# The sorted expert stage of an audio tower with its token stage two pairs ahead, its roots on ScalarE, and four buffers for normalised rows

## The chip, the cores and the metric

The kernel runs on one core of a Trainium2 chip. The metric is the device time of one execution in microseconds (us), the median of several runs. Engines are called PE (TensorE), DVE (VectorE), ACT (ScalarE), POOL (GpSimd) and SP (SyncE, which here only issues transfers). In the profile PEld is the weight load that goes with a matmul.

## The reference, cut to what matters

The tower takes 16 clips of 750 frames and makes of each 746 tokens with 128 features. Five layers follow (a convolution, a delta-rule attention, an expert-choice layer, a cross attention with a linear layer, an expert layer). The change lies in the last stage: the end of the cross attention and the last layer.

```
h = h + layer_norm(o + (o @ Wl.T + bl), ln3_g, ln3_b)        # o: normalised rows of the cross attention
x = (h - mean(h)) / sqrt(var(h) + 1e-5)                       # rows of 128
logits = x @ gate_w + gate_b                                  # 8 experts
topk_vals, topk_idx = top_k(logits, 2); weights = softmax(topk_vals)
y = relu(x @ w1[e] + b1[e]) @ w2[e] + b2[e]                   # for both experts e of a token
h = h + sum over the two experts of weights * y
```

## The kernel before, in words

`tail_phase` does this last stage. The 16 clips go in 8 pairs. A clip is 6 chunks of 128 tokens (the last has 106 rows). A pair passes through two parts.

**The front of a pair** finds where each token goes. ACT writes the normalised rows `ol` (`norm_out`). PE turns them (`turn_o`), ACT copies the result, PE multiplies by the linear layer (`lin`), DVE adds up and takes statistics (`linear_sum`, `variance`), POOL takes the root of the variance (`root`, an operation with power -0.5), DVE normalises and adds to `h` (`norm_sum`), takes statistics again, POOL takes a second root, and DVE writes the normalised rows `xl` (`norm_tokens`). PE turns `xl` (`turn_x`), computes the gate's logits (`logits`), DVE picks the two experts (`rank`), ACT takes an exponential for the weights (`gate`), PE sums counts over all tokens of the pair (`places`), and DVE makes of them the row of each token in a list sorted by expert (`places`, which writes `place` and counts up `placed`). At the end PE adds the experts' second biases (`wT`, `bias`).

**The experts of a pair** work on that sorted list. POOL writes each chunk of `xl` twice into the DRAM tensor `sorted_x` with an indirect DMA (`send`, 24 of them for a pair, line 1920). SP loads groups of four tiles of 128 rows (`tiles_in`, line 1869), three groups ahead. PE turns a group (`tiles`, line 2305), ACT copies it and copies each tile's own first weights (`own_weights`, line 2169), PE multiplies two tiles (`hidden`, line 2320), ACT applies bias and relu (line 2213), PE multiplies by the second weights (`output`, line 2335), ACT copies the group's result (line 2223), SP stores it to `sorted_y` (line 1888). There are 31 tiles: 8 groups, 16 steps of `hidden` and `output`. Later POOL fetches the rows back with 24 indirect DMAs (`fetch`, line 1928) and DVE adds them, weighted, to `h` (`combine`).

The order of the work on PE and ACT is written out by `TailPlan`. Both engines walk through one list. In it the front of pair p + 1 is cut into 15 items, and one of them is put behind each of the first 15 `hidden` steps of pair p. `places` is the eleventh item. DVE's order is a loop: the whole front of pair p + 1, then `combine` of pair p - 1. POOL's loop is: `shift` (adds `b3n` to `h`), the four roots of the next pair with the fetches of pair p - 1 between them, and then `send` of pair p + 1, which waits for `placed`. SP can load the first tiles of a pair only when all of its sends have landed. All engines work through their queues in order and meet at semaphores.

## Time and profile before

| what | value |
|---|---|
| median of 3 runs | 2692.08 us (2681.56 to 2692.51) |
| the profiled execution | 2691.26 us |
| its span in the profile | 2689.4 us |
| busy: PE, PEld, DVE, ACT, POOL | 71%, 60%, 52%, 43%, 41% of the span |
| last stage | from 1645 us of the span to its end |

The span is the time from the first to the last instruction of the profiled execution; 1.9 us of its time lie outside. Busy shares are means over stages that have different limits, so they say little about the last stage. Times in the rows below are microseconds from the start of the span, and a duration is that of one instruction or of several alike that follow each other.

### The profile page before, as it was taken

The numbers are of one execution on the slowest core, as the hardware profiler recorded it, in microseconds if no ns is written. First come the engines' busy times: TensorE is split into PE (matmuls) and PEld (weight loads), VectorE is DVE, ScalarE is ACT, GpSimd is POOL, SyncE is SP. The second block draws the span as 40 slices with busy tenths as digits, with TensorE's granted clock in tenths as the row PEclk, the third lists the DMA queues.
The fourth block names the chain that finished last, engine by engine and source line by source line (L and its number), as shares of the span: only waits on it lengthen the run. The fifth ranks groups of instructions, "written<-read, shape, count | busy, mean of one in ns | idle before, by whom it ended". The sixth has DMA issues, their size and how long they took to land. (4 is left out here: it accounts for less than half of the span.)

```text
span 2689.4 us, 51146 instructions
## 1 busy us (share of the span) xinstructions
PE 1910.4 (71%) x18818; PEld 1621.1 (60%) x18818; DVE 1411.2 (52%) x3536; ACT 1148.4 (43%) x3124; POOL 1110.4 (41%) x1051
## 2 busy tenths in 40 slices
PE   7699999986388588699999995375555566555542
PEld 6588877875277577577777774264554556445441
DVE  4846556547255355679899996252332424333200
ACT  4434333325245355356666663154343434434231
POOL 0012112100632633067777773425545445554533
PEclk9699999997578789899999997596766766676666
DMA  8001000002110110000000002112222222222222
GB/s 190 4 6 14 10 13 11 5 22 80 45 26 23 41 28 23 1 3 3 3 3 3 3 3 63 35 51 59 71 63 80 55 64 65 70 77 57 74 69 64
DMA packets 172598, 106.18 MB, mean 39 GB/s; under 512 B 60457, under 2 KB 160233, under 8 KB 171977
## 3 DMA queue, kind: packets, MB, share of 16 engines
q1 hardware_dynamic: 148040, 66.23, 9.7%
q0 software_dynamic: 24320, 36.73, 5.2%
q8 instruction: 156, 2.56, 0.4%
q14 instruction: 82, 0.66, 0.1%
HBM read 55.79 MB, written 46.92 MB: 38 GB/s over the span
## 5 line engine op out<-in xcount | busy, mean ns | idle before, releaser
L1920 POOL DMA_INDIRECT sorted_x<-t_xl,t_place x192 | 207.7, 1082 | 188.6 <-DVE t_place L2082 132.5
L1694 PE MATMUL banks<-qT,w 64*64 64x128 f32 x4608 | 272.2, 271 | 14.8 <-DVE eb L1597 12.2
L2335 PE MATMUL banks<-w,w 128*128 x992 | 191.0, 346 | 117.4 <-ACT w L2213 59.1
L1702 PE MATMUL banks<-eb,w 64*64 64x128 f32 x4608 | 272.4, 271 | 0.7 <-DVE eb L1597 0.7
L1694 PEld LDWEIGHTS banks<-qT,w 64*64 64x64 f32 x4608 | 249.2, 133 | 29.7 <-DVE eb L1597 16.9
L1928 POOL DMA_INDIRECT t_yg<-sorted_y,t_place x192 | 207.1, 1078 | 119.7 <-issue 64.6
L2335 PEld LDWEIGHTS banks<-w,w 128*128 128x128 f32 x992 | 163.5, 243 | 145.6 <-issue 144.7
L1702 PEld LDWEIGHTS banks<-eb,w 64*64 64x64 f32 x4608 | 249.2, 133 | 1.3 <-DVE eb L1597 1.1
L1237 POOL DMA_INDIRECT xg<-xs,rowu x184 | 177.8, 966 | 156.8 <-PE banks L1388 97.3
L1662 POOL TENSOR_TENSOR t<-eb 128x768 f32<-128x768 f32 x96 | 175.6, 1830 | 135.8 <-ACT eb L1642 125.1
L2320 PE MATMUL banks<-w,t_w_own 128*128 128x128 f32 x992 | 178.3, 338 | 57.4 <-ACT t_w_own L2169 51.3
L1597 DVE TENSOR_TENSOR eb<-eb,rd 128x1536 f32<-128x1536 f32 x96 | 211.6, 2204 | 1.6 <-ACT rd L1651 1.6
L2213 ACT ACTIVATE w<-banks,t_b 128x128 f32<-128x128 f32 x496 | 140.9, 368 | 152.9 <-remote 127.9
L2320 PEld LDWEIGHTS banks<-w,t_w_own 128*128 128x128 f32 x992 | 165.8, 252 | 61.9 <-issue 61.8
L1666 POOL TENSOR_TENSOR t<-t 128x384 f32<-128x384 f32 x96 | 180.9, 1885 | 7.5
L1593 DVE TENSOR_REDUCE nm<-banks 128x128 bf16<-128x1536 f32 x96 | 167.6, 1746 | 11.2 <-PE banks L1694 11.2
L2305 PE MATMUL banks<-ident,t_xs 128*128 128x128 f32 x248 | 55.2, 362 | 144.5 <-DMA t_xs<-sorted_x 144.5
L1642 ACT ACTIVATE eb<-banks 128x512 f32<-128x512 f32 x288 | 150.4, 598 | 1.1
L1903 POOL TENSOR_TENSOR t_rstd<-t_nv,t_minus_half 128x6 f32<-128x6 f32 x32 | 43.1, 1347 | 234.9 <-DVE t_nv L1995 234.8
L1183 DVE SCALAR_TENSOR_TENSOR x_yl<-banks,gates,x_yh 128x128 fp32r<-128x128 f32 x184 | 52.0, 344 | 165.5 <-ACT x_yh L1329 165.1
L1191 DVE TENSOR_SCALAR x_sel<-iota,place 128x748 fp32r<-128x748 f32 x184 | 102.8, 608 | 55.5 <-remote 44.6
L2305 PEld LDWEIGHTS banks<-ident,t_xs 128*128 128x128 f32 x248 | 36.0, 180 | 158.4 <-DMA t_xs<-sorted_x 158.2
(331 smaller groups left out, 4555.4 us busy)
## 6 DMA issues: line engine op xcount, KB each, us to landing
t_xs<-sorted_x SPq DMA_DIRECT2D x56, 256.0 KB
sorted_y<-t_ys SPq DMA_DIRECT2D x56, 256.0 KB
out<-h SPq DMA_DIRECT2D x16, 320.0 KB
sorted_x<-t_zero SPq DMA_DIRECT2D x2, 1984.0 KB, 12.3
xs<-r_xl SPq DMA_DIRECT2D x16, 192.0 KB, 2.9
sorted_x<-t_xl,t_place POOLq DMA_INDIRECT x192
t_yg<-sorted_y,t_place POOLq DMA_INDIRECT x192
h<-in_xT SPq DMA_DIRECT2D x4, 750.0 KB, 21.1
```

The costliest lines, as they stand in the source:

```text
L1237: nc.gpsimd.indirect_dma_start(out=xg[:, 4 * g + j, :], out_offset=None, in_=k.xs, in_offset=bass.IndirectOffsetOnAxis(ap=rowu[:, col:col ...
L1593: nc.vector.tensor_reduce(nm[:, n % 2, :], lbanks(n).rearrange("p v t -> p t v"), AX_X, ALU.max, negate=True).then_inc(m_ready, 1)
L1597: nc.vector.tensor_tensor(eb[:, w % 4], eb[:, w % 4], rd[:, w % 2, None, :].to_broadcast([P, FR, P]), ALU.mult).then_inc(w_ready, 1)
L1642: nc.scalar.activation(eb[:, e % 4, s * FB:(s + 1) * FB], lbanks(e)[:, s * FB:(s + 1) * FB], ACT.Exp).then_inc(e_ready, 1)
L1662: nc.gpsimd.tensor_tensor(t1[:], e[:, 0:6], e[:, 6:12], ALU.add).then_inc(tree, 1)
L1666: nc.gpsimd.tensor_tensor(t2[:], t1[:, 0:3], t1[:, 3:6], ALU.add).then_inc(tree, 1)
L1694: last = nc.tensor.matmul(lbanks(n)[place(n, hd), v, :], k.Kt[half(hd), v, :], qT[half(hd), n // NC % 2, (n % NC) * P:(n % NC + 1) * P], s ...
L1702: last = nc.tensor.matmul(k.ps[half(hd), 6, 0:P], k.Vd[place(a, hd), v, half(hd)], eb[place(a, hd), a % 4, v, :], start=(v == 0), stop=(v ...
L1920: nc.gpsimd.indirect_dma_start(out=k.sorted_x[p % 2], in_=xl[0:n, m, :], in_offset=None, out_offset=bass.IndirectOffsetOnAxis(ap=place[0:n ...
L1928: nc.gpsimd.indirect_dma_start(out=yg[0:n, j, m, :], out_offset=None, in_=k.sorted_y[p % 2], in_offset=bass.IndirectOffsetOnAxis(ap=place[ ...
L2320: last = nc.tensor.matmul(k.ps[:, 4 + x % 2, (2 * j + f) * P:(2 * j + f + 1) * P], w1_own[:, x % 2, j, f * P:(f + 1) * P], xsT[:, x // 2 % ...
L2335: last = nc.tensor.matmul(k.ps[:, 6 + G % 2, None, at:at + C], hid[:, x % 2, j, f, :], w2[:, f, bass.ds(e, 1), :], start=(f == 0), stop=(f ...
```

## The change

The front of a pair is now two pairs ahead of its experts: the list on PE and ACT begins with the fronts of pairs 0 and 1, and the front of pair p + 2 is spread over the 16 steps of pair p. It has 21 items instead of 15, since the roots and `norm_out` are items of their own; `places` is the sixteenth and comes behind the thirteenth `hidden` step instead of the eleventh. The last two pairs have no front beside them. The roots move from POOL to ACT, as a logarithm and an exponential with factor -0.5. The rows `xl` have four buffers (one is the memory of `video`), and `place`, `gt`, `ids` and `b1` have four instead of three, so that a send and the rows of a later pair don't meet. POOL's loop is now: `send` of pair p + 1, all 24 fetches of pair p - 1, `shift`. `weigh` of a pair's second clip comes behind `places` on DVE. The results of pair p - 2 are stored in pair p. What isn't shown is that `p % 3` became `p % 4` in the readers of the four small buffers.

```diff
-    FRONT = (("turn_o", 0), ("lin", 0), ("turn_o", 1), ("lin", 1), ("turn_x", 0), ("logits", 0), ("turn_x", 1),
-             ("logits", 1), ("gate", 0), ("gate", 1), ("places", 0), ("wT", 0), ("bias", 0), ("wT", 1), ("bias", 1))
+    FRONT = (("turn_o", 0), ("lin", 0), ("root0", 0), ("turn_o", 1), ("lin", 1), ("root1", 0), ("turn_x", 0),
+             ("root0", 1), ("logits", 0), ("norm", 2), ("root1", 1), ("turn_x", 1), ("gate", 0), ("norm", 3),
+             ("logits", 1), ("places", 0), ("gate", 1), ("wT", 0), ("bias", 0), ("wT", 1), ("bias", 1))
...
-        return [(kind, 2 * p + q) for kind, q in self.FRONT]
+        return [(kind, 2 * p + q) for kind, q in self.FRONT if 2 * p + q < B]
...
-        out, ahead = [], self.front(p + 1) if p + 1 < PAIRS else []
+        out, ahead = [], self.front(p + 2) if p + 2 < PAIRS else []
...
-            out += ahead[s:s + 1]
+            out += ahead[s * len(ahead) // steps:(s + 1) * len(ahead) // steps]
...
-        out = self.front(0)
+        out = self.front(0) + self.front(1)
...
-        xl = sb("t_xl", [P, 2 * NC, C])
+        xl = [sb(f"t_xl{x}", [P, NC, C]) for x in range(3)] + [k.video]
...
-        gt = sb("t_gt", [P, 3, 2, 2 * NC])
+        gt = sb("t_gt", [P, 4, 2, 2 * NC])
...
-        minus_half = sb("t_minus_half", [P, NC])
+        root = sb("t_root", [P, NC])
...
-        place = sb("t_place", [P, 3, 2, 2 * NC], U32)
+        place = sb("t_place", [P, 4, 2, 2 * NC], U32)
...
-                        sp.wait_ge(sent, SENT * (p + 1))
+                        sp.wait_ge(sent[p % 2], SENT * (p // 2 + 1))
...
-                    if p and g == GROUPS - 4:
+                    if p >= 2 and g == GROUPS // 2:
                         for q in range(2):
-                            result(2 * (p - 1) + q)
-                for q in range(2):
-                    result(2 * (PAIRS - 1) + q)
+                            result(2 * (p - 2) + q)
+                for b in range(B - 4, B):
...
-                def root(b, w):
-                    pool.wait_ge(varied, 2 * b + w + 1)
-                    nc.gpsimd.tensor_tensor(rstd[:, w, :], nv[:, 1, :], minus_half[:], ALU.pow).then_inc(rooted, 1)
-
...
-                                out=k.sorted_x[p % 2], in_=xl[0:n, m, :], in_offset=None,
-                                out_offset=bass.IndirectOffsetOnAxis(ap=place[0:n, p % 3, j, m:m + 1], axis=0),
-                            ).then_inc(sent, 16)
+                                out=k.sorted_x[p % 2], in_=xl[2 * (p % 2) + m // NC][0:n, m % NC, :], in_offset=None,
+                                out_offset=bass.IndirectOffsetOnAxis(ap=place[0:n, p % 4, j, m:m + 1], axis=0),
+                            ).then_inc(sent[p % 2], 16)
...
-                nc.gpsimd.memset(minus_half[:], -0.5).then_inc(made, 1)
-                pool.wait_ge(made, 5)
+                pool.wait_ge(made, 4)
                 every = [(m, j) for m in range(2 * NC) for j in range(2)]
-                for p in range(-1, PAIRS):
-                    ahead, behind = p + 1 < PAIRS, p >= 1
-                    if ahead:
-                        shift(2 * (p + 1))
-                        shift(2 * (p + 1) + 1)
-                        root(2 * (p + 1), 0)
-                    if behind:
+                for b in range(6):
+                    shift(b)
+                pool.wait_ge(blank, 32)
+                send(0)
+                for p in range(PAIRS):
+                    if p + 1 < PAIRS:
+                        send(p + 1)
+                    if p >= 1:
                         fetch_ready(p - 1)
-                    for n, (q, w) in enumerate(((0, 1), (1, 0), (1, 1))):
-                        if behind:
-                            fetch(p - 1, every[3 * n:3 * n + 3])
-                        if ahead:
-                            root(2 * (p + 1) + q, w)
-                    if behind:
-                        fetch(p - 1, every[9:])
-                    if ahead:
-                        if p == -1:
-                            pool.wait_ge(blank, 32)
-                        send(p + 1)
+                        fetch(p - 1, every)
+                    for b in range(2 * (p + 3), min(2 * (p + 4), B)):
+                        shift(b)
...
-                    if b % 2 == 0 and b:
-                        dve.wait_ge(sent, SENT * (b // 2))
+                    if b % 2 == 0 and b >= 4:
+                        dve.wait_ge(sent[b // 2 % 2], SENT * (b // 4))
...
-                for p in range(-1, PAIRS):
-                    if p + 1 < PAIRS:
-                        b = 2 * (p + 1)
+                for p in range(-2, PAIRS):
+                    b = 2 * (p + 2)
+                    if b < B:
                         linear_sum(b)
                         norm_sum(b)
                         linear_sum(b + 1)
...
                         norm_tokens(b + 1)
                         weigh(b)
                         rank(b + 1)
+                        places(p + 2)
                         weigh(b + 1)
-                        places(p + 1)
                     if p >= 1:
                         combine(2 * (p - 1))
-                    if p + 1 < PAIRS:
+                    if b < B:
                         bias(b)
                     if p >= 1:
                         combine(2 * (p - 1) + 1)
-                    if p + 1 < PAIRS:
+                    if b < B:
                         bias(b + 1)
...
-                nc.scalar.preload_act_table_set("exp_and_others")
+                nc.scalar.preload_act_table_set("natural_log_exp_and_others")
...
+                    elif kind == "norm":
+                        norm_out(x)
+                    elif kind in ("root0", "root1"):
+                        w = int(kind[-1])
+                        act.wait_ge(varied, 2 * x + w + 1)
+                        nc.scalar.activation(root[:, :], nv[:, 1, :], ACT.Ln).then_inc(logged, 1)
+                        act.wait_ge(logged, 2 * x + w + 1)
+                        nc.scalar.activation(rstd[:, w, :], root[:, :], ACT.Exp, scale=-0.5).then_inc(rooted, 1)
...
-                        p, g = divmod(x, GROUPS)
-                        if g == 0 and p + 2 < PAIRS + 1 and p + 1 < PAIRS:
-                            norm_out(2 * (p + 1))
-                        if g == 1 and p + 1 < PAIRS:
-                            norm_out(2 * (p + 1) + 1)
...
-                                last = nc.tensor.transpose(k.ps[:, g, j * P:(j + 1) * P], xl[:, q * NC + g * GC + j, :],
+                                last = nc.tensor.transpose(k.ps[:, g, j * P:(j + 1) * P], xl[x % 4][:, g * GC + j, :],
```

On POOL, in the middle of the stage, the order of before has this for a pair (t_yg rows are fetches, sorted_x rows are sends, t_rstd rows are roots, h rows are the shift):

```order
L1928 DMA t_yg<-sorted_y,t_place 128x128 x3
L1903 TENSOR_TENSOR t_rstd<-t_nv,t_minus_half 128x6
L1928 DMA t_yg<-sorted_y,t_place 128x128
L1928 DMA t_yg<-sorted_y,t_place 106x128 x2
L1928 DMA t_yg<-sorted_y,t_place 128x128 x10
L1928 DMA t_yg<-sorted_y,t_place 106x128 x2
L1920 DMA sorted_x<-t_xl,t_place 3968x128 x24
L1908 TENSOR_TENSOR h<-h,b3n 128x384 x4
L1903 TENSOR_TENSOR t_rstd<-t_nv,t_minus_half 128x6
```

And this stands at the same place after the change:

```order
L1904 TENSOR_TENSOR h<-h,b3n 128x384 x4
L1916 DMA sorted_x<-t_xl,t_place 3968x128 x24
L1924 DMA t_yg<-sorted_y,t_place 128x128 x10
L1924 DMA t_yg<-sorted_y,t_place 106x128 x2
L1924 DMA t_yg<-sorted_y,t_place 128x128 x10
L1924 DMA t_yg<-sorted_y,t_place 106x128 x2
L1904 TENSOR_TENSOR h<-h,b3n 128x384 x4
```

The four roots that stood between the first fetches are gone from POOL, and the 24 sends and 24 fetches follow each other.

On PE, at the start of the stage, before (t_ol and t_wl rows are `turn_o` and `lin`, t_wt and t_wT rows are `wT` and `bias`, t_xs rows are the first tiles of the experts, t_w_own rows are `hidden`):

```order
L2290 MATMUL banks<-ident,t_wt 128x128
L2298 MATMUL banks<-b_1,t_wT 128x384 x2
L2305 MATMUL banks<-ident,t_xs 128x128 x8
L2320 MATMUL banks<-w_0,t_w_own 128x128 x4
L2242 MATMUL banks<-ident,t_ol 128x128 x6
```

And after the change:

```order
L2281 MATMUL banks<-ident,t_wt 128x128
L2289 MATMUL banks<-b_1,t_wT 128x384 x2
L2233 MATMUL banks<-ident,t_ol 128x128 x6
L2240 MATMUL banks<-t_wl,w_0 128x128 x6
L2233 MATMUL banks<-ident,t_ol 128x128 x6
L2240 MATMUL banks<-t_wl,w_0 128x128 x6
L2253 MATMUL banks<-ident,t_xl 128x128 x6
L2259 MATMUL banks<-gate,w_0 128x8 x6
L2253 MATMUL banks<-ident,video 128x128 x6
```

Behind the last bias of the first front now stands the whole front of the second pair, and the experts' first tiles come behind it.

## Rows read from the trace of the kernel before

**Rows 1.** The first line of the profile's page.

```profile
span 2689.4 us, 51146 instructions
```

**Rows 2.** Chain that ended last, POOL's shift at first and last pair of the steady part.

```profile
1836.41 3.83 POOL h L1908 x4
...
2430.73 3.84 POOL h L1908 x4
```

**Rows 3.** Who waited for whom from 1700 us on: total, times, longest.

```profile
POOL sorted_x L1920 <- DVE t_place L2082: 132.5, 8, 23.8
...
PE banks L2262 <- DVE t_xl L2022: 55.9, 18, 6.3
```

**Rows 4.** Timeline from a pair's first send to the next pair's first `hidden`.

```profile
2161.94 1.01 POOL L1920 DMA_INDIRECT sorted_x<-t_xl,t_place  x1 [17.44 <-DVE t_place L2082]
...
2193.46 1.56 POOL L1920 DMA_INDIRECT sorted_x<-t_xl,t_place  x1 [0.30 <-issue]
...
2198.08 0.37 SPq L1869 DMA_DIRECT2D t_xs<-sorted_x  x1
...
2201.22 1.11 PE L2305 MATMUL banks<-ident,t_xs 128*128 128x128 f32 x4 [1.21 <-DMA t_xs<-sorted_x]
...
2208.82 2.05 PE L2320 MATMUL banks<-w,t_w_own 128*128 128x128 f32 x8 [4.64 <-ACT t_w_own L2169]
```

**Rows 5.** Timeline, `hidden` on PE and its relu on ACT: outside, inside fetches, inside sends.

```profile
2105.09 1.66 PE L2320 MATMUL banks<-w,t_w_own 128*128 128x128 f32 x8
2106.94 1.12 ACT L2213 ACTIVATE w<-banks,t_b 128x128 f32<-128x128 f32 x4
...
2142.74 1.14 ACT L2213 ACTIVATE w<-banks,t_b 128x128 f32<-128x128 f32 x4 [6.78 <-remote]
...
2187.54 1.06 PE L2320 MATMUL banks<-w,t_w_own 128*128 128x128 f32 x4
...
2195.03 1.14 ACT L2213 ACTIVATE w<-banks,t_b 128x128 f32<-128x128 f32 x4 [11.73 <-remote]
```

**Rows 6.** Timeline of PE, the last pair's `hidden` steps; 24 fetches run from 2558.86.

```profile
2560.63 3.75 PE L2320 MATMUL banks<-w,t_w_own 128*128 128x128 f32 x16 [1.93 <-ACT t_w_own L2169]
...
2566.81 1.06 PE L2320 MATMUL banks<-w,t_w_own 128*128 128x128 f32 x8
...
2576.32 2.05 PE L2320 MATMUL banks<-w,t_w_own 128*128 128x128 f32 x8 [7.55 <-ACT t_w_own L2169]
...
2598.01 1.92 PE L2320 MATMUL banks<-w,t_w_own 128*128 128x128 f32 x8
```

**Rows 7.** Timeline of PE, first and fourteenth `hidden` of the first pair.

```profile
1746.30 2.05 PE L2320 MATMUL banks<-w,t_w_own 128*128 128x128 f32 x8 [5.62 <-ACT t_w_own L2169]
...
1809.54 1.06 PE L2320 MATMUL banks<-w,t_w_own 128*128 128x128 f32 x8
```

**Rows 8.** One line each: a root on POOL, an exponential on ACT (ns: shortest/median/longest).

```profile
L1903 POOL TENSOR_TENSOR t_rstd<-t_nv,t_minus_half x32: 1318/1352/1376, 1657.7 to 2478.8; 128x6 f32<-128x6 f32 x32
...
L2187 ACT ACTIVATE t_ex<-t_pm x16: 200/219/223, 1685.4 to 2505.7; 128x6 f32<-128x6 f32 x16
```

**Rows 9.** Timeline of the first front: first turn, places known, last bias, first tiles.

```profile
1648.61 1.51 PE L2242 MATMUL banks<-ident,t_ol 128*128 128x128 f32 x6 [8.67 <-DMA t_valid<-in_tail_valid]
...
1699.66 0.18 DVE L2082 CAST t_place<-t_placef 128x24 uint32<-128x24 f32 x1
...
1708.04 0.55 DVE L2103 TENSOR_TENSOR h<-h,banks 128x384 f32<-128x384 f32 x1 [0.73 <-PE banks L2298]
...
1738.71 1.97 PE L2305 MATMUL banks<-ident,t_xs 128*128 128x128 f32 x8 [30.71 <-DMA t_xs<-sorted_x]
```

**Rows 10.** Timeline, the last pair's first tiles and last copy of results.

```profile
2555.49 1.11 PE L2305 MATMUL banks<-ident,t_xs 128*128 128x128 f32 x4 [1.33 <-DMA t_xs<-sorted_x]
...
2642.87 0.49 ACT L2223 ACTIVATE t_ys<-banks 128x384 f32<-128x384 f32 x1 [2.17 <-PE banks L2335]
```

34 lines of the change are left out of this document (17 added, 17 removed).

## The prediction, made before the changed kernel ran

> **What bounds the kernel now.** I read the page, then the chain that ended last, the waits from 1700 us on, and the timelines of single pairs. The change touches the last stage alone, 1044 us of the span of 2689.4 us [rows 1]. There a pair takes 118.9 us: POOL's shift, once in each pair, moves from 1836.41 to 2430.73 us in five pairs [rows 2].
>
> The timeline shows a closed loop [rows 4]. The places of a pair are known at about 2161.7 us and the first send starts at 2161.94. The sends follow each other, 24 of them, until 2193.46 + 1.56 = 2195.02: 33.1 us. SP loads at 2198.08, PE turns the first tiles at 2201.22, the first `hidden` of the next pair is at 2208.82. So 46.9 us pass from first send to first `hidden`, and the remaining 72.0 us are the eleven steps with the front between them, until the next places. POOL waited for places 132.5 us in all [rows 3]: it isn't the bound, its answer is in the loop. PE waited another 55.9 us for `xl` [rows 3], 7 to 8 us a pair.
>
> The second thing to see is how PE hands work over. Outside POOL's series of transfers the relu follows its `hidden` at once: PE starts at 2105.09 and takes 1.66 us, ACT starts at 2106.94. Within a series of sends a `hidden` that began at 2187.54 and took 1.06 us is followed at 2195.03, 6.4 us late, and ACT had then been idle 11.73 us; in a series of fetches ACT stood 6.78 us until 2142.74 [rows 5]. So while POOL issues one indirect transfer after the other, ACT hears of PE's work several us late. In the last pair, which has no front, 24 fetches run from 2558.86 us: `hidden` steps start at 2560.63 (two of them), 2566.81 and 2576.32, and the next only at 2598.01, after the series [rows 6]. The first 6 us of a series look free. Without a series 13 steps take 1809.54 - 1746.30 = 63.2 us, 4.86 us a step, DVE's waits included [rows 7].
>
> A rule speaks against this reading. The Trainium skill, page "SBUF — State Buffer", section "SBUF: two separate sides", says that PE and ACT never wait on anyone at their SBUF ports and that a DMA and a compute operation can't slow each other. By it the delays would have another cause and POOL's series would cost nothing. The late starts above are measured, whatever their mechanism; what the rule would make of the time is the last rival.
>
> **The change part by part.** *Sends ahead.* With the front two pairs ahead, sends of pair p + 1 start at its places in pair p - 1 and must be there a whole pair later, so the first tiles are loaded early. The gap between pairs goes: from 2201.22 back to the end of the pair before nothing is gained, since the last steps fill the sends, but the 2208.82 - 2195.02 = 13.8 us from the last send to the first `hidden` go, less some 2 us that tiles and weights still need.
>
> *Roots.* Four roots of 1.35 us on POOL become eight short instructions on ACT of about 0.22 us, by the exponential of the same shape [rows 8]; a logarithm isn't in the trace, and I bound it by 0.20 us and 0.29 us (a relu of 128x128, a quarter of 1.14 us). That shortens the serial chain of a front by 4 x 0.9 = 3.6 us. It also takes from POOL what kept its fetches apart: before, nine of the 24 went in threes with roots between (the order above), and only the last 15 in one series. ACT now waits in its queue for DVE's variances, and the relus behind a root wait with it. I price that at nothing in the steps, with the 7 us of PE's waits for `xl` as the cover that the wider spacing gives back, and at 3 to 6 us a pair if it is gone.
>
> *POOL's series.* Sends of a pair (33.1 us) start at places, behind the 13th step; by their end the pair is done, and the 24 fetches follow, another 33.1 us. That is one series of 66.2 us in each pair. How many of the 16 steps pass in it is the term that decides. From the sends of before: four steps began, the last at 2187.54. From the last pair's fetches: four began, but none between 2576.32 and 2598.01, so I count three. Together seven, less up to one because the free first 6 us come once and not twice. I take 6.5, with 5 and 8 as bounds (one step less in each half than measured with the run-in lost; and four in each half). The period is then 66.2 + (16 - 6.5) x 4.86 = 112.4 us; by the bounds 119.7 and 105.1.
>
> *Start.* The front of pair 1 stood beside the experts of pair 0 and now precedes them. PE's first turn is at 1648.61 and places are known at 1699.66, 51.1 us, now 47.5. The last bias ends at 1708.6 [rows 9]. Front 0 gains 3.6 us too, so front 1 has its places at 1708.6 - 3.6 + 47.5 = 1752.5. The sends of pair 0 lie on 25 us of it; I take 10 us of delay (0 to 17): 1762.5. Biases take 9 us as in front 0, tiles and weights 5 (7.6 us before from 1738.71 to 1746.30, less `norm_out` in between): first `hidden` at 1776.5 instead of 1746.30.
>
> *Small edits.* Four buffers, `sent` split in two and results stored two pairs later put nothing on the path: SP issues a transfer in 0.4 us, and the out transfers keep half a pair of room. Were a result late, SP's loads behind it would wait, and PE's tiles after that.
>
> **The sum**, in span time. First `hidden` 1776.5. To the places of pair 2: 12.5 steps x 4.86 = 60.8, and 10 for what is left of the sends of pair 1 (0 to 15): 1847.3. Five periods of 112.4: 2409.3. The sends of pair 7 with the end of pair 5: 33.1, 2442.4. Pairs 6 and 7 have no front and are like the last pair of before, 2642.87 + 0.49 - 2555.49 = 87.9 us each [rows 10]: 2618.2. From there to the end as before, 2689.4 - 2643.4 = 46.0: 2664.2. Outside the span lie 1.9 us: **2666 us**. The profiled execution of before took 2691.26 us, the median is 2692.08, so I don't correct. Each us of the period counts five times, everything else adds to 2102.2 + 1.9; the change breaks even at a period of 117.4 us, which is 5.5 steps in the series.
>
> **The rivals.**
> 1. *The series costs more than it did (slower).* Place: the first five steps of a pair, where `turn_o`, `lin`, the first roots and the second clip's `turn_o` and `lin` now meet the fetches. Each needs a handover from PE; before, they ran before POOL's first long series. ACT then stands at a root behind a late `lin` with the relus behind it. One more handover late by 6.4 to 6.8 us [rows 5] that doesn't overlap with one of the experts makes 119, two make 125.5: 2732 us. It decides slower from a period of 120.1 on. For it: the order on ACT, and `wT` and `bias` of the second clip now in one step. Against: a relu's and a front item's waits can run out together.
> 2. *The series costs less.* In the trace of before the series of 15 fetches had one delay of 6.78 us, not one every 7 us. With eight steps or more the period is 105.1 or less: 2629 us or less.
> 3. *Nothing visible.* Between periods of 114.7 and 120.1 the gain of the gap is eaten by the start (30 us) and the longer series: about 2692 us.
> 4. *The delays aren't POOL's.* Then the period is 16 x 4.86 = 77.8 us, POOL's 70 us of work just below it, and the time 2104.1 + 5 x 77.8 - 20 = 2473 us. This is what the rule of the page on SBUF would give. Rows 5 and 6 speak against it.
> That the sends don't get ahead at all is excluded: they have about 112 us for 33.
>
> **How the numbers follow.** My forecast (2640 to 2678 us) has 0.36, rival 2 has 0.15, rival 4 0.03; these are faster by over 0.5%: 0.54. Rival 3 has 0.21, rival 1 0.25. Half a per cent, 13.5 us, is about what can be told from no change here, since the three runs of before span 11 us. The range goes from 2618 (eight steps, start as cheap as its bound) to 2712 (five steps, start 7 us dearer), which leaves out most of rival 1 and rival 4. The forecast's own range is 2640 to 2678.
>
> **What would show it.** Shift to shift on POOL 112 us instead of 118.9. Sends begun while the experts of the pair before the last run, and no wait of PE for the first tiles of a pair. One series of 48 transfers in each pair, with relus 6 us late in it, and 6 to 7 `hidden` steps in its 66 us. First `hidden` near 1777 us. Roots of two times 0.22 us on ACT, and no wait of PE over 3 us for `xl`. I'd be wrong if ACT stood long before roots, if the fetches didn't follow the sends in one series, or if steps outside a series took clearly more or less than 4.86 us.

## The result: 1.2% slower, and the profile after

The changed kernel takes 2722.5 us (median of 4 runs, 2717.9 to 2729.35) against 2692.3 us of the kernel before on the same chip: ratio 1.012, interval 1.008 to 1.016. The forecast was 2666 us, faster. The profiled execution of the changed kernel took 2726.44 us, its span 2724.6 us.

The page begins (share of the span in brackets, instructions behind x):

```profile
span 2724.6 us, 51176 instructions
## 1 busy us (share of the span) xinstructions
PE 1928.3 (71%) x18818; PEld 1630.6 (60%) x18818; DVE 1412.4 (52%) x3536; ACT 1162.3 (43%) x3188; POOL 1064.1 (39%) x1018
```

First the places, which mark the pairs: of the cast of `place` from pair 2's on, the first and last start; then, in the timeline, the first send of pair 1 and the first `hidden`.

```profile
L2070 DVE CAST t_place<-t_placef x6: 178/178/179, 1852.1 to 2470.5; 128x24 uint32<-128x24 f32 x6
...
1762.78 0.98 POOL L1916 DMA_INDIRECT sorted_x<-t_xl,t_place  x1 [29.96 <-DVE t_place L2070]
...
1775.90 1.41 PE L2311 MATMUL banks<-w,t_w_own 128*128 128x128 f32 x5 [2.12 <-ACT t_w_own L2157]
```

Five periods take 2470.5 - 1852.1 = 618.4 us: 123.7 us a pair, where 118.7 us stood before (there the steady part, from 1922.6 to 2516.0 us) and 112.4 us were forecast.

The timeline of POOL in one pair (start, duration, then in brackets the idle time before and what ended it): first send, last send, first fetch, last fetch, shift.

```profile
2224.00 1.01 POOL L1916 DMA_INDIRECT sorted_x<-t_xl,t_place  x1 [55.73 <-DVE t_place L2070]
...
2255.41 1.56 POOL L1916 DMA_INDIRECT sorted_x<-video,t_place  x1 [0.31 <-issue]
2257.27 0.98 POOL L1924 DMA_INDIRECT t_yg<-sorted_y,t_place  x1 [0.30 <-issue]
...
2287.97 1.57 POOL L1924 DMA_INDIRECT t_yg<-sorted_y,t_place  x1 [0.30 <-issue]
2289.57 3.85 POOL L1904 TENSOR_TENSOR h<-h,b3n 128x384 f32<-128x384 f32 x4
```

That is the series of 48 transfers: 2224.00 to 2289.54, 65.5 us; in the five series of 48 (from 1852.60 to 2412.32 us) 4 or 5 `hidden` begin and 4 relus, counted in the timelines. Three windows of this pair: the first 11 us of the series, the other 55 us, and 52 us behind it (busy us and instructions of each engine, mean granted clock of TensorE, DMA share).

```profile
2224.00:2235.00 11.00, 6.21 (x28) 4.29 (x29) 10.48 (x38) 3.85 (x14) 8.56 (x9) 0.91 0.48 136
2235.00:2290.00 55.00, 20.34 (x80) 17.38 (x80) 2.17 (x7) 7.83 (x19) 43.09 (x41) 0.59 0.20 54
2294.00:2346.00 52.00, 39.74 (x271) 36.39 (x272) 26.59 (x128) 34.97 (x105) 0.00 (x0) 0.87 0.24 65
```

Behind the series PE does 271 matmuls in 52 us, 5.2 per us; in its last 55 us 80, 1.5 per us. The timeline of PE near the end of the series shows the matmuls of one `hidden`, which have no wait between them:

```profile
2266.72 0.55 PE L2311 MATMUL banks<-w,t_w_own 128*128 128x128 f32 x2
2268.35 0.27 PE L2311 MATMUL banks<-w,t_w_own 128*128 128x128 f32 x1 [1.07 <-issue]
2271.14 0.37 PE L2311 MATMUL banks<-w,t_w_own 128*128 128x128 f32 x1 [2.52 <-issue]
2273.93 0.37 PE L2311 MATMUL banks<-w,t_w_own 128*128 128x128 f32 x1 [2.42 <-issue]
2275.34 0.37 PE L2311 MATMUL banks<-w,t_w_own 128*128 128x128 f32 x1 [1.04 <-issue]
```

A matmul of 0.3 us every 1.4 to 2.8 us, and the idle time between is put down to "issue": PE waited for nothing that the profile shows.

The other engines also take up PE's work late, as the prediction had read it from the trace of before. Of the same series, on PE the first two `hidden` of the pair and the second half of a `lin`, on ACT the relus, on DVE the sum that takes `lin`'s first half:

```profile
2247.67 2.04 PE L2311 MATMUL banks<-w,t_w_own 128*128 128x128 f32 x8 [7.35 <-issue]
...
2250.79 1.92 PE L2311 MATMUL banks<-w,t_w_own 128*128 128x128 f32 x8
...
2262.72 1.65 PE L2240 MATMUL banks<-t_wl,w 128*128 128x128 f32 x6 [0.48 <-ACT w L2167]
```
```profile
2256.98 1.14 ACT L2204 ACTIVATE w<-banks,t_b 128x128 f32<-128x128 f32 x4 [7.30 <-remote]
...
2278.18 1.15 ACT L2204 ACTIVATE w<-banks,t_b 128x128 f32<-128x128 f32 x4 [14.43 <-remote]
```
```profile
2290.84 0.56 DVE L1968 TENSOR_TENSOR t_ol<-banks,bl 128x384 f32<-128x384 f32 x1 [53.66 <-remote]
```

By these records the first `hidden` ends at 2249.71 and its relu starts at 2256.98; the second ends at 2252.71 and its relu starts at 2278.18, after ACT had stood 14.43 us; `lin`'s first half has ended before its second begins at 2262.72, and DVE starts at 2290.84, just behind the series. Behind it the same sum follows `lin` by 0.1 us (2299.86, 2299.96). The ends of matmuls are modelled, which doesn't make 7 to 28 us.

Of the waits from 1700 us on (us, times, longest), these matter:

```profile
POOL sorted_x L1916 <- DVE t_place L2070: 399.5, 8, 58.7
ACT w L2204 <- remote: 145.4, 16, 17.9
PE banks L2311 <- issue: 74.8, 39, 8.9
PE banks L2296 <- DMA t_xs<-sorted_x: 64.9, 24, 8.8
PE banks L2240 <- ACT w L2167: 60.3, 16, 10.6
ACT t_root L2178 <- DVE t_nv L1983: 21.4, 8, 11.2
PE banks L2253 <- DVE t_xl L2010: 12.8, 17, 3.7
PE banks L2253 <- DVE video L2010: 11.6, 5, 7.7
```

In the same view of the kernel before, the relus, `hidden` and `lin` have:

```profile
ACT w L2213 <- remote: 127.9, 18, 11.7
PE banks L2320 <- issue: 5.9, 3, 4.6
PE banks L2249 <- ACT w L2179: 0.4, 1, 0.4
```

POOL now stands 399.5 us before places, three times what it did [rows 3]: it runs ahead and isn't in the loop any more. PE's waits for `xl` (one of its four buffers is `video`) fell from 55.9 to 24.4 us. What grew is PE's standing at and within `hidden` with no wait that the profile shows, from 5.9 to 74.8 us, and its wait at `lin` for ACT's copy of `turn_o`, from 0.4 to 60.3 us; in each of the five series the longest wait at `lin` is 6.6 to 10.6 us. The relus' waits for PE grew less, from 127.9 to 145.4 us.

### The profile page after: what moved, and what is told of

It reads as the page before. It is cut to its first block and busy times, and to the rows that moved or that the text cites. A ratio compares the mean times of both kernels' runs of the same rounds, so it can differ in the third digit from the quotient of the medians.

```text
span 2724.6 us, 51176 instructions
## 1 busy us (share of the span) xinstructions
PE 1928.3 (71%) x18818; PEld 1630.6 (60%) x18818; DVE 1412.4 (52%) x3536; ACT 1162.3 (43%) x3188; POOL 1064.1 (39%) x1018
## 5 line engine op out<-in xcount | busy, mean ns | idle before, releaser
L1916 POOL DMA_INDIRECT sorted_x<-t_xl,t_place x144 | 155.3, 1079 | 441.0 <-DVE t_place L2070 399.5
L2311 PE MATMUL banks<-w,t_w_own 128*128 128x128 f32 x992 | 179.5, 330 | 116.4 <-issue 74.8
L2204 ACT ACTIVATE w<-banks,t_b 128x128 f32<-128x128 f32 x496 | 141.1, 367 | 169.4 <-remote 145.4
L1968 DVE TENSOR_TENSOR t_ol<-banks,bl 128x384 f32<-128x384 f32 x32 | 17.5, 557 | 324.3 <-remote 300.4
L2101 DVE SCALAR_TENSOR_TENSOR h<-t_yg,t_gt,h 128x128 f32<-128x128 f32 x192 | 53.5, 347 | 190.3 <-DMA t_yg<-sorted_y,t_place 126.1
L1427 PE MATMUL banks<-x_sel,x_yh 128*128 128x374 f32 (+1 forms) x384 | 124.2, 406 | 2.8 <-ACT x_oT L1338 1.8
```

Source lines behind the costliest of these rows:

```text
L1916: nc.gpsimd.indirect_dma_start(out=k.sorted_x[p % 2], in_=xl[2 * (p % 2) + m // NC][0:n, m % NC, :], in_offset=None, out_offset=bass.Indir ...
L2204: last = nc.scalar.activation(hid[:, x % 2, j, f, :], k.ps[:, 4 + x % 2, (2 * j + f) * P:(2 * j + f + 1) * P], ACT.Relu, bias=b1[:, p % 4, ...
L2311: last = nc.tensor.matmul(k.ps[:, 4 + x % 2, (2 * j + f) * P:(2 * j + f + 1) * P], w1_own[:, x % 2, j, f * P:(f + 1) * P], xsT[:, x // 2 % ...
```

## The experiments

The ratio is always to the kernel before, run on the same chip; the period is the mean time from places to places, from pair 2's to pair 7's unless said. Numbers from profiled executions are of one execution each.

**Does the series cost, or the new order?** One edit to the changed kernel:

```
+for i in range(8):
+    pool.wait_ge(h_ready, HALVES * p + 3 + i)
+    fetch(p - 1, every[3 * i:3 * i + 3])
-fetch(p - 1, every)
```

> The changed kernel with one edit: the 24 fetches of a pair are issued in eight batches of three, one batch after each of eight hidden steps of the experts, instead of all at once behind the sends. Theory A (PE and its handovers are slow for as long as POOL issues one indirect transfer after the other; in the changed kernel 4.2 steps pass in a series of 65.6 us where 13.5 would pass outside it): a batch of three takes 4.1 us, less than a step, so the steps beside the batches cost some 5 to 6.5 us each. The period falls from 123.7 us to 33 + about 13 x 5.5 = 100 us or so (92 to 108), the time to 2722 - 5 x 24 = about 2600 us (2560 to 2645). Theory B (the order of the items and the roots on ACT make the pair long, not the series): the period stays at 120 to 124 us and the time at 2705 to 2725 us.

Measured: 2574.64 us, ratio 0.964 (0.9605 to 0.967), period (2343.3 - 1840.4) / 5 = 100.6 us. The order of items, the roots on ACT and the buffers are those of the changed kernel, and it is 3.6% faster than the kernel before. Theory A holds.

```profile
L2072 DVE CAST t_place<-t_placef x6: 177/178/180, 1840.4 to 2343.3; 128x24 uint32<-128x24 f32 x6
```

Without the fetches (`if p == 1: fetch(p - 1, every)`, and the combines wait for pair 0's alone, so part of the work is left out):

> The changed kernel without the fetches of all pairs but the first: the combines of later pairs use the rows fetched for pair 0, so this part of the computation is left out; DVE, ACT, PE and the sends do all that they did. Theory A (the series slows PE): only the 33 us of sends are left of the series, with some 3 steps in them, so the period is 33 + 13 x 4.9 = 97 us, and the last two pairs and the end lose their fetches too (10 us each, and 33 us at the end): 2722 - 5 x 27 - 20 - 33 = about 2535 us (2500 to 2570). Theory B (order of items, roots on ACT): the period stays above 115 us, and only the end is shorter: 2640 to 2680 us.

Measured: 2513.69 us, ratio 0.942, period 95.3 us over the four pairs without fetches (1954.4 to 2335.7 us). Spread, the 24 fetches cost 5.3 us a pair; in one series behind the sends, 28.4 us.

With 60 sums in their place:

> As the run without the fetches (the same part of the computation is left out), but POOL does 60 sums of 128x128 in each pair where the fetches stood, each waiting for the one before: POOL is as busy, and reads and writes SBUF, but starts no transfers. If what slows PE and its handovers is POOL being busy with instructions or its use of SBUF, the time comes back to near that of the changed kernel, 2660 to 2720 us, with handovers several us late beside the sums. If it is the issue of indirect transfers, or their packets, the time stays within 1% of that of the run without the fetches, and handovers beside the sums follow within some tens of ns.

Measured: 2540.46 us, ratio 0.950, period 100.3 us (1963.8 to 2365.0 us, four pairs). That is 1.1% over the run without fetches, just outside the second case: some 5 us a pair come from POOL being busy, not 28, though the 60 sums took 28.70 us, near the 33 us of the fetches. It is the transfers.

The kernel before with its roots first and then all 24 fetches:

> The kernel before with one edit: the three remaining roots of a pair come first and then all 24 fetches in one series, where nine of them went in threes with roots between. If a long series costs more than short ones (theory A in its form that length decides), the series grows from 15 to 24 transfers; 9 x 1.38 = 12.4 us more of a pair lie in a series, where a step takes 15.6 us instead of 4.9 us: 8 us a pair longer, six pairs, about 2740 us (2715 to 2765). If the three first batches already slowed PE just as much, or were not the cover, the time stays within 0.5% of 2692 us. If the earlier roots are worth more than the spacing, it is faster, down to 2670 us.

Measured: 2733.21 us, ratio 1.0235 (1.020 to 1.027), period (2555.3 - 1913.6) / 5 = 128.3 us, 9.6 us longer; 63 us over the 2670.11 us of the kernel before on that chip. The roots on POOL had kept nine fetches out of the long series, and that was worth more than the whole change costs. In this run a pair has two series of 24 with some 15 us between them; 3 and 4 `hidden` begin in them, seven in all, where one series of 48 had 4 or 5.

**Sends spread too, and the kernel before spread.** To the edit of the first run comes `if p >= 2 and (2 * m + j) % 3 == 0: pool.wait_ge(h_ready, HALVES * (p - 1) - 3 + (2 * m + j) // 3)` ahead of a send, with the fetches from step 5 on (3 without sends):

> The changed kernel with sends and fetches in batches of three, one batch after each hidden step: sends after steps 13 to 16 of one pair and 1 to 4 of the next, fetches after steps 5 to 12. Theory A (what costs is a series longer than a step; in the run with fetches in threes, a step outside the sends took (100.6 - 33) / 12.8 = 5.3 us with the batches in it): every step costs 5.3 to 5.8 us, the period falls from 100.6 to 85 to 93 us, and the ratio to the kernel before from 0.964 to 0.93 to 0.95. Rival C (with 16 batches in 16 steps POOL is busy for 66 of 90 us, and it is that share which costs, not the length of a series): the period stays at 98 to 103 us and the ratio at 0.96 to 0.97.

Measured: 2529.74 us, ratio 0.9405 (0.938 to 0.943), period 96.5 us. In the range by the ratio; the period fell by less than expected and lies between the two cases.

In the kernel before, `fetch(p - 1, every[9:])` becomes five batches of three, each behind `pool.wait_ge(h_ready, HALVES * p + 7 + i)`:

> The kernel before with its last 15 fetches of a pair also in threes, one batch after each of the hidden steps 7 to 11. Front, roots and buffers stay as they were. Theory A: 21 us of series in which some 1.5 to 2 steps pass become five short batches; 21 / 4.86 - 2 = 2.3 steps, less what the batches still cost, is 8 to 11 us a pair, the period falls from 119 to 108 to 111 us: ratio 0.97 to 0.98. If the kernel before had no loss there, since its front hid it: 0.995 to 1.005. Beside the changed kernel with the same spacing (0.964) it also tells what the front two pairs ahead and the roots on ACT are worth by themselves: by the 13.8 us of a pair's gap they should be worth 8 us a pair, less 30 us of start.

Measured: 2638.47 us, ratio 0.981, period 112.6 us, 6.1 us less: just short of the expected gain. The kernel before lost time to its series as well.

**What of a transfer costs.** The fetch replaced by `nc.gpsimd.dma_start(yg[0:n, j, m, :], k.sorted_y[(p - 1) % 2][m * P:m * P + n, :])`:

> The changed kernel with each fetch of rows by index replaced by a plain transfer of as many rows of the same size, issued on POOL in the same place (it leaves out the gathering, so the combines add other rows). If POOL's work of writing an indirect transfer is what slows PE, the 24 plain ones cost nearly nothing and the time comes near that of the run without fetches: ratio 0.94 to 0.955. If it is the transfers' own bytes or packets, or their semaphores, the ratio stays at 0.99 to 1.015.

And `n = rows(m % NC) if p == 0 else 16` in `fetch`:

> The changed kernel with 16 rows instead of 128 (106) in each fetch, from the second pair's on; as many transfers, an eighth of the rows (the other rows keep the first pair's values, so part of the gathering is left out). If the number of rows sets what a transfer costs PE (each row a descriptor that POOL writes), the time comes near that of the run without fetches, ratio 0.94 to 0.96, and the transfers themselves get shorter than 0.95 us. If the number of transfers sets it, the ratio stays at 0.99 to 1.015 and they keep their 0.95 us.

Measured: plain 2552.07 us (median of three runs; the fourth took 4674.85 us, for a reason that nothing here shows), ratio 0.949, period 101.8 us; few rows 2720.08 us, ratio 1.013 (1.011 to 1.016), period 123.3 us. The two groups in the lists of their fetches (minimum/median/maximum ns):

```profile
L1952 POOL DMA_DIRECT2D t_yg<-sorted_y x168: 534/586/652, 1877.7 to 2469.0; - x168
```
```profile
L1924 POOL DMA_INDIRECT t_yg<-sorted_y,t_place x192: 833/844/1568, 1867.0 to 2696.3; - x192
```

An eighth of the rows saves 0.1 us of 0.95 and nothing of the time. The number of indirect transfers counts, not their rows or bytes. The plain ones are also over sooner (0.59 us each, without breaks), so this run alone doesn't tell their kind from the shorter series.

**Breaks without regard to the experts, other batches, roots alone.** Ahead of every three transfers of sends (from pair 2's) and fetches:

```
def pause():
    for i in range(3):
        if paused[0]:
            pool.wait_ge(pauses, paused[0])
        paused[0] += 1
        nc.gpsimd.tensor_tensor(zero[:], zero[:], zero[:], ALU.add).then_inc(pauses, 1)
```

> The changed kernel with a pause behind every three transfers of a pair: POOL does three chained sums of 128x128 (0.48 us each in the run with sums), and nothing waits for a step of the experts. The 48 transfers then take 66 + 16 x 1.5 = 90 us instead of 66. If the length of an unbroken series is what costs (the batches of three in the earlier runs left handovers free), the steps beside it run at 5.3 to 6 us, the period is 95 to 105 us, and the ratio 0.94 to 0.975. If each transfer costs PE the same whatever is between (then the runs with threes gained by where the batches stood, each behind a relu), the 48 transfers take from the pair what they take in the changed kernel, and the ratio is 0.99 to 1.03.

Measured: 2481.38 us, ratio 0.927 (0.924 to 0.931). POOL does more and the kernel is 7% faster, more than either case had. The period is 92.6 us over the last four; the shift at 2106.57 us is followed by the first pause at 2110.37, so POOL itself was the bound now.

The kernel before with the four roots on ACT at the places of the changed kernel, fetches in threes behind steps 3 to 10:

> The kernel before with the roots of the variances on ACT in the order of the changed kernel, and, as POOL then has no roots to keep its fetches apart, all 24 in threes behind the steps 3 to 10. Front one pair ahead and buffers as before. To be read beside the kernel before with threes and the roots on POOL (0.981). If the roots on ACT are worth the shorter chain (4 x 0.9 us of 112.6 us a pair): 0.965 to 0.975. If ACT standing at a root behind DVE's variance, with relus behind it, costs as much or more: 0.98 to 1.00. What is left from here to the changed kernel with threes (0.964) is the front two pairs ahead.

Measured: 2593.19 us, ratio 0.968 (0.966 to 0.971), period 107.8 us. Beside 0.981: roots on ACT, with the fetches that they set free spaced too, are worth 1.3%. ACT standing at a root doesn't cost what rival 1 feared. From 0.968 to 0.964, less than the intervals tell apart, is left for the front two pairs ahead while the sends are one series: the period is 7.2 us shorter (100.6), 36 us in five, and of these the first `hidden`, some 30 us later with the front two pairs ahead (1775.90 against 1746.30 us), takes most away.

Four batches of six behind steps 4, 6, 8, 10:

> The changed kernel with its 24 fetches in four batches of six, behind the steps 4, 6, 8 and 10, instead of eight batches of three (ratio 0.964). If a series is free up to some 6 us (read from the kernel before) and each us beyond it costs the 0.7 us that it costs in a long one, four batches of 8.2 us cost 4 x 2.2 x 0.7 = 6 us a pair more: ratio 0.975 to 0.985. If only the long series costs: 0.96 to 0.968.

Measured: 2589.74 us, ratio 0.969 (0.965 to 0.972), period 106.4 us. The period agrees with the first case (6 us longer), the ratio lies between the two ranges, and its interval overlaps that of the threes. By the period a batch of six isn't free, though it ends within the 11 us that a series leaves free in the next run.

**PE by itself.** The two probes ran once each. Behind the last combine, `for i in range(600): nc.tensor.transpose(k.ps[:, 0, 0:P], k.ident[:, :], k.ident[:, :])` beside 24 fetches, and two kinds of rounds:

> The changed kernel with a probe behind its last combine (its outputs are complete by then): three times POOL issues the 24 fetches of the last pair again, with nothing else on the chip but, in the first, 600 transposes on PE with no wait between them; in the second, 80 rounds of a transpose on PE and a copy on ACT that wait for each other; in the third, 80 rounds of a copy on DVE and one on ACT. Each is longer than the 33 us of transfers, so each has a stretch without them to compare with. If what costs is late news of finished work from PE, the stream runs as fast in the series as after it, and the rounds of PE and ACT take 5 us or more in it instead of under 1 us. If PE itself is held up, the stream is slower in the series too. If every semaphore is late, the rounds of DVE and ACT are slow as well; if only PE's are, they are not. If none of the three is slower by over 10%, what costs in the kernel is something that the probe lacks (weights chosen by a register, SP's loads, the other transfers).

Windows of PE alone, and its timeline:

```profile
2704.00:2714.00 10.00, 10.00 (x69) 0.73 0.33 86
2714.00:2736.00 22.00, 10.75 (x49) 0.71 0.19 46
2740.00:2790.00 50.00, 50.00 (x459) 1.00 0.00 1
```
```profile
2703.82 11.21 PE L2353 MATMUL banks<-ident 128*128 128x128 f32 x76 [42.90 <-DVE h L2111]
2716.04 0.49 PE L2353 MATMUL banks<-ident 128*128 128x128 f32 x3 [1.01 <-issue]
...
2730.91 0.80 PE L2353 MATMUL banks<-ident 128*128 128x128 f32 x3 [1.73 <-issue]
...
2736.54 1.10 PE L2353 MATMUL banks<-ident 128*128 128x128 f32 x4 [1.73 <-issue]
2737.97 53.75 PE L2353 MATMUL banks<-ident 128*128 128x128 f32 x481 [0.33 <-issue]
```

Nothing else of the kernel is left beside this but the last stores. PE runs freely for 11 us of the series, then stands again and again for 1 to 1.7 us though it waits for nothing, and is free 2 us after the last transfer (2736.2 us). Before the first stall it does 6.9 transposes per us at a granted clock of 0.73, then 2.2 at 0.71, after the series 9.2 at 1.00: the clock hardly moved when the stalls began. The rounds of PE and ACT didn't slow: in the series a transpose began every 0.84 us (2810.20, 2811.04), after it too (2839.67, 2840.51). Those of DVE and ACT took 0.67 us in the series and 0.60 after it, slower by 11%. So news of finished work isn't late where PE does one transpose in 0.84 us, which is less than it still does in the series when nothing makes it wait. A full stream is held up though it waits for no news. The late relus of the kernel lie between the two, and no run has a full stream whose single pieces another engine waits for.

The second probe has seven stretches, in the order of its expectation (columns: PE, PEld, DVE, ACT, POOL, clock, DMA share, GB/s; ACT's and DVE's stretch each in and after the series):

> The changed kernel with a longer probe behind its last combine. Seven times POOL issues 24 transfers. Beside the first five PE runs 400 transposes with no wait between them: (1) transfers in threes with one sum of 0.48 us between, (2) in threes with three sums, (3) in sixes with three sums, (4) one series with 16 rows a transfer, (5) one series of plain transfers of 128 rows. Beside the sixth ACT copies 200 times, beside the seventh DVE, both with nothing to wait for but themselves. In the first probe the stream ran freely for 11 us of the series, then fell from 9.2 to under 2 transposes per us. If the unbroken length is what counts: no stall in (2) and (3), few in (1), and stalls in (4) as in the first probe from the tenth transfer on. If the rate over many us counts: stalls in (3) and (1) too, only later. (5): if only indirect transfers hold PE up, none. (6) and (7): if PE alone is held up, their rates in and after the series are equal within 5%.

```profile
2722.00:2757.00 35.00, 29.09 (x202) 26.07 (x202) 0.13 (x1) 0.00 (x0) 28.26 (x31) 0.84 0.21 54
2781.00:2822.00 41.00, 41.00 (x378) 41.00 (x377) 0.00 (x0) 0.00 (x0) 33.82 (x45) 1.00 0.15 37
2826.00:2862.00 36.00, 31.42 (x261) 28.38 (x260) 0.00 (x0) 0.00 (x0) 28.94 (x33) 1.00 0.16 42
2877.00:2905.00 28.00, 11.89 (x89) 9.95 (x86) 0.00 (x0) 0.00 (x0) 20.19 (x24) 0.74 0.03 7
2947.00:2960.00 13.00, 13.00 (x122) 13.00 (x121) 0.00 (x0) 0.00 (x0) 12.64 (x24) 1.00 0.40 115
2990.00:3022.60 32.60, 0.16 (x2) 0.00 (x0) 0.00 (x0) 29.38 (x96) 25.16 (x24) 0.54 0.18 45
3023.00:3055.00 32.00, 0.00 (x0) 0.00 (x0) 0.00 (x0) 29.01 (x95) 0.00 (x0) 0.50 0.01 3
3059.00:3091.00 32.00, 0.00 (x0) 0.00 (x0) 28.75 (x95) 0.00 (x0) 24.90 (x24) 0.50 0.18 46
3092.00:3116.00 24.00, 0.00 (x0) 0.00 (x0) 20.84 (x92) 0.00 (x0) 0.00 (x0) 0.50 0.01 2
```

Threes with three sums (a transfer every 1.7 us): 378 transposes in 41 us, no stall. Threes with one sum, and sixes with three (1.43 and 1.5 us): 202 in 35 us and 261 in 36 us, with stalls from 11 and 13 us on. So the unbroken length isn't what counts, by which both would have been free. Few rows: 89 in 28 us with stalls from 8 us on, worse than full rows; the transfers follow each other faster, every 1.15 us. Plain: no stall in its 12.8 us. ACT copies at one rate, every 0.34 us, in and after the series.

**The rate in the kernel.** In `pause`, and for sixes and twos in its places (sixes from pair 1's sends on):

```
-    for i in range(3):
+    for i in range(1):    (one sum per 3, one sum per 2)
+    for i in range(2):    (two sums per 3)
+if p >= 1 and (2 * m + j) % 6 == 0: pause()      fetch(p - 1, every[6 * i:6 * i + 6])
+if p >= 2 and (2 * m + j) % 2 == 0: pause()      fetch(p - 1, every[2 * i:2 * i + 2])
```

> The kernel with pauses (ratio 0.927), with one sum instead of three in each pause. There POOL was busy all but 5 us of a pair's 92.5 us, so it had become what sets the period. If a break of any length is enough, 48 transfers and 16 breaks take some 75 us, the period falls to 80 to 86 us, and the ratio to 0.905 to 0.92. If a break of 0.5 us is too short for PE to get free: 0.94 to 1.0.

> The same with two sums in each pause: POOL needs some 83 us a pair. If breaks of 1 us are enough, the period is 85 to 89 us and the ratio 0.91 to 0.925. If not: 0.93 to 0.97.

> The same with three sums in each pause, but only behind every six transfers: POOL needs 66 + 8 x 1.5 = 78 us a pair. If six transfers (8.2 us) are free, as in the first probe, where the first 11 us of a series cost nothing: period 81 to 87 us, ratio 0.905 to 0.925. If the backlog builds up over several batches: 0.94 to 0.98.

> The kernel with pauses, with one sum of 0.48 us behind every two transfers. By the second probe a pause of one sum takes 0.6 us in all, so a transfer comes every 1.55 us on the mean: between 1.50 us (sixes with three sums), where PE's stream was held up, and 1.6 us (threes with two sums), where the kernel ran at 0.919. If the mean rate alone decides and its limit lies below 1.55 us: period 82 to 86 us, ratio 0.905 to 0.92. If the limit lies above 1.55 us, or a break must last 1 us or more: 0.93 to 0.96.

| pauses | from transfer to transfer, mean over one pair, us | period, last four, us | ratio (interval) |
|---|---|---|---|
| none (changed kernel) | 1.36 | 124.0 | 1.012 (1.008 to 1.016) |
| one sum per 3 | 1.47 | 107.3 | 0.973 (0.970 to 0.976) |
| one sum per 2 | 1.53 | 100.9 | 0.950 (0.947 to 0.953) |
| three sums per 6 | 1.55 | 101.1 | 0.953 (0.948 to 0.958) |
| two sums per 3 | 1.63 | 88.4 | 0.919 (0.916 to 0.922) |
| three sums per 3 | 1.78 | 92.6 | 0.927 (0.924 to 0.931) |

The two of nearly equal rate, 1.53 and 1.55 us, agree in period and time though their breaks differ threefold: where POOL breaks off by itself, the rate decides. Up to 1.63 us each tenth of a us more between transfers shortens a pair by some 13 us; at 1.78 us POOL becomes the bound. In three of the four runs (one sum per 3, three per 6, one per 2) the second case of the expectation came: one sum is too short a break, and six transfers in a row aren't free; two sums per 3 came as in its first case. The rate isn't all: with batches tied to steps (the run with both in threes) a transfer comes every 1.8 to 1.9 us, and the period is 96.5 us. Why wasn't looked into. Two sums per 3, 2472.57 us, is the fastest kernel of this study, 8% under the kernel before and, by the ratios, 9% under the changed one (0.919 / 1.012).

**Two pairs ahead, by itself.** The kernel with the roots on ACT and the front one pair ahead, with pauses of two sums ahead of every three sends (from pair 1's) and fetches:

> The kernel before with the roots on ACT and pauses of two sums behind every three transfers of sends and fetches: front one pair ahead, otherwise what made 0.919 with the front two pairs ahead. There the sends lie in the loop: places, sends, first tiles, first hidden. With pauses they take 38 instead of 33 us, and in them PE has only the 3 to 4 last steps of the pair, which end sooner but wait for nothing. So the period should be 108 + 5 = 113 us or a little less, as fetches cost nothing in either: ratio 0.975 to 0.99, and two pairs ahead are worth 6% at this spacing, where they were worth 0.5% with sends in one series. If the spacing of sends helps here as well: 0.95 to 0.965.

Measured: 2625.87 us, ratio 0.985 (0.983 to 0.988), period 112.7 us. At the same pauses the front two pairs ahead, with the order and the buffers that go with it, takes 0.919, 6.7% less. The expectation held.

## Why the prediction was wrong

- **The step that failed** is "POOL's series": "Together seven, less up to one because the free first 6 us come once and not twice. I take 6.5". Of the 16 steps, 16 - (123.7 - 66.2) / 4.86 = 4.2 passed in the series, and counted they are 4 or 5. Seven for two series was right: the kernel before with its fetches together has 3 and 4. What joining them takes away was put at up to one step and is two to three. The free part is 11 us and not 6 (first probe), and behind it PE gets little further. From the measured period, (123.7 - 77.8) / 55.2 = 0.83 us are lost of each us behind the first 11; this estimate gives 77.8 + 0.83 x 22.1 = 96.1 us for the kernel without fetches, which had 95.3. By it a series of 33.1 us has 3.0 steps in it, as I had counted, and one of 66.2 us 4.2: most of the three steps are the free part, which I counted nearly twice. By the same estimate two series of 33 us, each after a rest, lose some 37 us, one of 66 us 46.
- **The rest of the sum held, in part by luck.** First `hidden` 1775.90 us (forecast 1776.5); places of pair 1 just ahead of 1762.78 (1762.5); places of pair 2 at 1852.3 (1847.3); from pair 7's places to the end 253.9 us (254.9). The miss is 5 x 11.3 us in the periods and 5 us in the first pair. In the last term errors cancel: pair 5 ended 42 us behind the places and not 33, and pairs 6 and 7 took 83 and 82 us and not 87.9.
- **Rival 1 named the side, the size (2732 us) and the place**: `turn_o` and `lin` meet the fetches, and `lin` waits for one handover in each series, 6.6 to 10.6 us, which the kernel before didn't have. Its other half, ACT standing at roots, isn't borne out: the roots on ACT were no loss in the kernel before. With the same order and spaced fetches the kernel gained 3.6%, so the order costs only through what runs beside it. How much of the 123.7 - 77.8 = 46 us a pair is this handover and how much PE's own standing, no run tells apart, since spacing removes both.
- **The reading of the trace** was half right. PE's work is taken up late in POOL's series, as read, and by more than read: the relu at 2195.03 us [rows 5] is one of two tiles (x4), so it belongs to the `hidden` before that of 2187.54, which has one tile. That one began at 2177.66 and ended at 2179.71, so what was read as 6.4 us late is some 15 us. What I didn't see is that PE also stands still within a group whose matmuls wait for nothing. The gaps between the last pair's `hidden` steps in [rows 6] aren't of this kind: the trace puts the 7.55 us ahead of 2576.32 down to ACT.
- **"It also takes from POOL what kept its fetches apart"** was seen and priced at nothing beyond the count. In the kernel before this alone is worth 9.6 us a pair.
- **Roots, buffers, small edits**: two times 0.21 us on ACT, as priced. Its waits before roots come nearly all in the first two fronts, before the first `hidden`; from 1775 us on they are 3.7 us. PE's waits for tiles, 64.9 us, were 144.5 us in the same view of the kernel before.
- **The gap** was given 13.8 us a pair. It is worth more with PE free, 0.985 against 0.919 or 112.7 - 88.4 = 24 us a pair, and less with the sends in one series, 107.8 - 100.6 = 7.2 us.
- **Rival 4** was nearer than its 0.03 suggests in one way: PE isn't bound to be slow beside transfers. The Trainium skill, page "SBUF — State Buffer", section "SBUF: two separate sides", lets PE wait on nobody at its SBUF port. No run contradicts it for the port. But what I derived from it, no loss, was wrong: PE is held up at issue.

What holds PE up, and makes others take up its work late, stays open. The runs show that it depends on the rate of indirect transfers (free at 1.7 us each, not at 1.5), not on rows or bytes, that it sets in after 8 to 13 us, that plain transfers (24 in 12.8 us, a short stretch) don't do it, and that ACT's own copies aren't touched. Something that needs between 1.5 and 1.7 us for each indirect transfer, and falls behind at a faster rate, would fit; no run shows it, nor whether the standing and the late handovers have one cause. Not tried: a plain series of over 13 us.

## What to carry to other kernels

A series of indirect transfers on POOL has a price on PE that its own rows don't show: look at how often PE's matmuls of one group start inside and outside it, and how long the next engine takes to follow, and price the series as a free start and a lossy rest, not as steps per us. Before you merge two series, or take away the small work between transfers, ask whether that work was a pause; here 1 us of idle sums behind every three transfers turned a loss of 1.2% into a gain of 8%. Moving a stage ahead pays once what it moves next to is harmless, so try the spacing first and the move second.

## What the runs showed of the hardware

- PE with no waits, beside indirect transfers every 1.3 to 1.4 us: 69 transposes in the first 10 us, 49 in the 22 us behind them (granted clock 0.73 and 0.71), 9.2 per us afterwards (1.00). ACT's copies kept 0.34 us each.
- Work of PE is taken up late in a dense series: DVE's sum behind `lin` starts 28 us after it in the series shown, 0.1 us after it outside. With one transpose in 0.84 us on PE, ACT follows it at once in a series too (first probe).
- DVE's copies of 128x128, each waiting for the one before, came every 0.34 us beside the series (95 in 32 us) and every 0.26 us after it (92 in 24 us): 29% slower, where under 5% had stood for PE alone being held up. The Trainium skill, page "SBUF — State Buffer", section "Who interferes with whom", gives DVE a port pair shared with GpSimd, which copies among others can take, and says that the one that comes second is blocked until the other has finished. Here mostly every fourth copy came 0.2 us late, and the longest distance of two was 1.08 us: a block for the length of a 0.95 us transfer isn't what most of these copies met.
- Indirect transfers of 106 rows took 1.56 us (2255.41), those of 128 rows 0.96 us, and those of 16 rows 0.84 us: fewer rows aren't always quicker.
- The granted clock of TensorE was 0.59 on the mean in the 55 us of the series in which PE did little, and 0.87 behind it. Whether that adds to the loss wasn't measured apart.
